# Second expert products of a mixture layer: three fp16 products of high and low parts in place of one fp32 product

### What is the reference?

```python
gates = _route(flat_x, Wr)            # expert 0 always, and the best of experts 1..7
out = jnp.zeros_like(flat_x)
for e in range(NUM_EXPERTS):
    h = jax.nn.silu(flat_x @ W1[e].T) * (flat_x @ W3[e].T)
    out = out + gates[:, e:e + 1] * (h @ W2[e].T)
```

### Which lines change?

The gated values and the second weights are split into fp16 high and low parts, and `down` becomes three fp16 products for each fp32 one, all summed in PSUM. On ScalarE each block gets two more copies (the high parts); on VectorE the product is written back into `silu`, and two subtractions give the low parts. The silu of the next block now waits for the low parts (`f_lo`), as they read the same tile. The seven routed second weights are split during the blocks of expert 0: high parts in blocks 3 to 9 (`down_hi`), low parts in blocks 4 to 10 (`down_lo`). The second weights of expert 0 no longer have a load of their own early on; they go through the staging slots as a ninth load and are split in the attention stage. The weights carry the factor WS, so the gates are divided by WS twice. The loops of the first expert on ScalarE and VectorE are unrolled.

```diff
-        w2_first = sb("w2_first", [P, FB, D])
+        w2_first = sb("w2_first", [P, 2, FB, D], F16)
-        hid = F.take([P, 2, FB, BW])
+        hid_hi = F.take([P, 2, FB, BW], F16)
+        hid_lo = F.take([P, 2, FB, BW], F16)
-        w2_sb = Z.take([P, E, FB, D])
+        w2_raw = Z.take([P, R, FB, D])
+        w2_sb = Z.take([P, R, 2, FB, D], F16)
-        NHALF = 2 * E
+        NHALF = 2 * E + 1
+        def split_weight(j, part):
+            if j == 2 * E:
+                return w2_first[:, part].rearrange("p f d -> p (f d)")
+            return w13h[:, j // 2, j % 2, part, :]
...
             def load_w(e):
+                if e < E:
...
+                else:
+                    sp.dma_start(wstage[:, e % 4, 0, :].rearrange("p (f d) -> p f d", d=D), w2[:, 0]
+                                 ).then_inc(S[f"stage_in{e % 4}"], 16)
-            sp.dma_start(w2_first[:], w2[:, 0]).then_inc(S["w2_first_in"], 16)
-                if n >= 7 and n % 2 == 1 and 4 + (n - 7) // 2 < E:
+                if n >= 7 and n % 2 == 1 and 4 + (n - 7) // 2 <= E:
-            sp.dma_start(w2_sb[:, 1:E], w2[:, 1:E]).then_inc(S["w2_in"], 16)
+            sp.dma_start(w2_raw, w2[:, 1:E]).then_inc(S["w2_in"], 16)
...
-            def silu_of(n):
+            def hidden_hi(n, u):
                 for half in range(2):
                     act.wait_ge(S["f_a"], 2 * n + half + 1)
-                    wait(act, S["f_h"], 2 * n + half - 1)
+                    wait(act, S["f_lo"], 2 * n + half - 1)
                     act.activation(silu[:, half, :], PS[:, 2 + 4 * half, :], ACT.Silu, scale=1.0 / WS
                                    ).then_inc(S["f_silu"], 1)
+                wait(act, S["f_y"], n - 1)
+                for half in range(2):
+                    act.wait_ge(S["f_h"], 2 * n + half + 1)
+                    act.activation(hid_hi[:, u, 2 * half:2 * half + 2, :].rearrange("p f t -> p (f t)"),
+                                   silu[:, half, :], ACT.Copy).then_inc(S["f_hi"], 1)
...
+            def down_hi(n):
+                if 0 <= n < R:
+                    act.wait_ge(S["w2_in"], 16)
+                    act.activation(w2_sb[:, n, 0].rearrange("p f d -> p (f d)"), w2_raw[:, n].rearrange("p f d -> p (f d)"),
+                                   ACT.Copy, scale=WS).then_inc(S["w2_hi"], 1)
...
-            loop(act, N0 // 2 - 1, first_expert)
-            silu_of(N0 - 2)
+            for n in range(N0 - 2):
+                hidden_hi(n, n % 2)
+                down_hi(n - 3)
+            hidden_hi(N0 - 2, 0)
...
             def hidden(n, u):
-                wait(dve, S["f_y"], n - 1)
                 for half in range(2):
                     dve.wait_ge(S["f_silu"], 2 * n + half + 1)
                     dve.wait_ge(S["f_b"], 2 * n + half + 1)
-                    dve.tensor_tensor(hid[:, u, 2 * half:2 * half + 2, :].rearrange("p f t -> p (f t)"),
-                                      silu[:, half, :], PS[:, 3 + 4 * half, :], ALU.mult).then_inc(S["f_h"], 1)
+                    dve.tensor_tensor(silu[:, half, :], silu[:, half, :], PS[:, 3 + 4 * half, :], ALU.mult
+                                      ).then_inc(S["f_h"], 1)
+                wait(dve, S["f_y"], n - 1)
+                for half in range(2):
+                    dve.wait_ge(S["f_hi"], 2 * n + half + 1)
+                    blocks = slice(2 * half, 2 * half + 2)
+                    dve.tensor_tensor(hid_lo[:, u, blocks, :].rearrange("p f t -> p (f t)"), silu[:, half, :],
+                                      hid_hi[:, u, blocks, :].rearrange("p f t -> p (f t)"), ALU.subtract
+                                      ).then_inc(S["f_lo"], 1)
...
+            def down_lo(n):
+                if 0 <= n < R:
+                    dve.wait_ge(S["w2_hi"], n + 1)
+                    part = [w2_sb[:, n, k].rearrange("p f d -> p (f d)") for k in range(2)]
+                    dve.scalar_tensor_tensor(part[1], w2_raw[:, n].rearrange("p f d -> p (f d)"), WS, part[0],
+                                             ALU.mult, ALU.subtract).then_inc(S["w2_lo"], 1)
...
-            loop(dve, N0 // 2 - 1, first_expert)
+            for n in range(1, N0 - 1):
+                hidden(n, n % 2)
+                add_first(n - 1, 1 - n % 2)
+                down_lo(n - 4)
...
             def down(n, u, weights):
-                pe.wait_ge(S["f_h"], 2 * n + 2)
+                pe.wait_ge(S["f_lo"], 2 * n + 2)
                 for t in range(BT):
+                    tok, y = slice(t * P, (t + 1) * P), PS[:, 4 + u, t * D:(t + 1) * D]
                     for f in range(FB):
-                        last = mm(PS[:, 4 + u, t * D:(t + 1) * D], hid[:, u, f, t * P:(t + 1) * P], weights[:, f, :],
-                                  f == 0, f == FB - 1)
+                        mm(y, hid_hi[:, u, f, tok], weights[0][:, f, :], f == 0, False)
+                        mm(y, hid_lo[:, u, f, tok], weights[0][:, f, :], False, False)
+                        last = mm(y, hid_hi[:, u, f, tok], weights[1][:, f, :], False, f == FB - 1)
                 last.then_inc(S["f_y"], 1)
...
-            pe.wait_ge(S["w2_in"], 16)
+            pe.wait_ge(S["w2_lo"], R)
```

More of the change, by code:

```diff
@@ L334, in load_w @@
             def load_w(e):
-                sp.dma_start(wstage[:, e % 4, :, :], w13[:, e:e + 1].rearrange("p o w f -> p (o w) f")
-                             ).then_inc(S[f"stage_in{e % 4}"], 16)
+                if e < E:
+                    sp.dma_start(wstage[:, e % 4, :, :], w13[:, e:e + 1].rearrange("p o w f -> p (o w) f")
+                                 ).then_inc(S[f"stage_in{e % 4}"], 16)
+                else:
+                    sp.dma_start(wstage[:, e % 4, 0, :].rearrange("p (f d) -> p f d", d=D), w2[:, 0]
+                                 ).then_inc(S[f"stage_in{e % 4}"], 16)
             sp.wait_ge(S["xl_ready"], 4)
@@ L628, in high_w @@
                     act.wait_ge(S[f"stage_in{e % 4}"], 16 * (e // 4) + 16)
-                    act.activation(w13h[:, e, w, 0, :], wstage[:, e % 4, w, :], ACT.Copy, scale=WS).then_inc(S["w_hi"], 1)
+                    act.activation(split_weight(j, 0), wstage[:, e % 4, w, :], ACT.Copy, scale=WS).then_inc(S["w_hi"], 1)
             def attend(i):
@@ L696, in y_copy @@
                                    scale=gate_sb[:, bass.ds(n * BT + t, 1)]).then_inc(S["y_sb"], 1)
-            def first_expert(i):
-                for v in range(2):
-                    silu_of(2 * i + v)
+            def down_hi(n):
[3 more added lines that the diff above has]
+                                   ACT.Copy, scale=WS).then_inc(S["w2_hi"], 1)
             def routed(i):
@@ L705, in routed @@
                     sorted_hi(n + 1, 1 - u)
-                    silu_of(N0 + n)
+                    hidden_hi(N0 + n, u)
                     y_copy(n - 1, 1 - u, i)
             act.wait_ge(S["w_lo"], NHALF)
-            loop(act, N0 // 2 - 1, first_expert)
-            silu_of(N0 - 2)
+            for n in range(N0 - 2):
+                hidden_hi(n, n % 2)
+                down_hi(n - 3)
+            hidden_hi(N0 - 2, 0)
             sorted_hi(0, 0)
-            silu_of(N0 - 1)
+            hidden_hi(N0 - 1, 1)
             sorted_hi(1, 1)
-            silu_of(N0)
+            hidden_hi(N0, 0)
             loop(act, NBLK // 2 - 1, routed, peel=2)
-            silu_of(N0 + NBLK - 1)
+            hidden_hi(N0 + NBLK - 1, 1)
             y_copy(NBLK - 2, 0, NBLK // 2 - 1)
@@ L759, in low_w @@
                     dve.wait_ge(S["w_hi"], j + 1)
-                    dve.scalar_tensor_tensor(w13h[:, e, w, 1, :], wstage[:, e % 4, w, :], WS, w13h[:, e, w, 0, :],
+                    dve.scalar_tensor_tensor(split_weight(j, 1), wstage[:, e % 4, w, :], WS, split_weight(j, 0),
                                              ALU.mult, ALU.subtract).then_inc(S["w_lo"], 1)
@@ L806, in _ @@
             link(dve.reciprocal(den, den2), "router")
-            dve.scalar_tensor_tensor(g0, rexp[:, :, 0], 1.0 / WS, den, ALU.mult, ALU.mult).then_inc(S["gates"], 1)
-            dve.scalar_tensor_tensor(rows[:, :, D + 1], ptop, 1.0 / WS, den, ALU.mult, ALU.mult).then_inc(S["gates"], 1)
+            dve.scalar_tensor_tensor(g0, rexp[:, :, 0], 1.0 / WS ** 2, den, ALU.mult, ALU.mult).then_inc(S["gates"], 1)
+            dve.scalar_tensor_tensor(rows[:, :, D + 1], ptop, 1.0 / WS ** 2, den, ALU.mult, ALU.mult).then_inc(S["gates"], 1)
             link(dve.tensor_tensor(eq, eq, cc("order").unsqueeze(1).broadcast_to([P, NCH, R]), ALU.mult), "router")
@@ L1036, in _ @@
             pe.wait_ge(S["dl_in"], 16 * 3)
-            pe.wait_ge(S["w2_first_in"], 16)
             pe.wait_ge(S["wo_ready"], 1)
@@ L1154, in down_first @@
                 wait(pe, S["dve_y"], BT * n - BT)
-                down(n, u, w2_first[:])
+                down(n, u, [w2_first[:, part] for part in range(2)])
             def down_routed(n, u, e):
@@ L1161, in down_routed @@
                     pe.wait_ge(S["y_sb"], BT * n - BT)
```

(2 more changed lines are left out.)

### What does the profiler show before the change?

The page is one execution under the profiler, slowest core; times in us unless marked ns, Lnnn a source line. Parts: engine busy times, 40 slices in busy tenths (PEclk is TensorE's granted clock), DMA queues, the critical chain, the costliest instruction groups (busy, mean ns, idle before and its releaser), DMA issues.

```text
span 388.9 us, 13404 instructions
## 1 busy us (share of the span) xinstructions
PE 344.3 (89%) x4922; PEld 284.7 (73%) x4922; DVE 211.5 (54%) x493; ACT 172.5 (44%) x390; POOL 234.7 (60%) x292
## 2 busy tenths in 40 slices
PE   1778896899989999999989999996799998999980
PEld 0767664466656677777779999996699997999970
DVE  5973570446998998778434444443244443444420
ACT  1344798245656655555443222231144443444430
POOL 5432050766999999999489992000066665666673
PEclk9999999557999999999999999999699999999996
DMA  9587049311355221222331000111144443444332
GB/s 228 204 265 258 0 126 166 104 45 46 104 127 150 67 64 51 61 69 69 103 139 42 27 27 27 30 39 39 32 53 60 57 65 45 56 66 60 29 33 21
DMA packets 47500, 31.62 MB, mean 81 GB/s; under 512 B 12542, under 2 KB 45182, under 8 KB 47198
## 3 DMA queue, kind: packets, MB, share of 16 engines
q1 hardware_dynamic: 39662, 22.94, 22.3%
q0 software_dynamic: 7504, 7.95, 11.6%
q10 hardware_dynamic: 288, 0.09, 0.1%
HBM read 18.17 MB, written 12.79 MB: 80 GB/s over the span
## 4 chain that ended last, share of the span: by engine, by line
PE 51%; POOL 24%; issue 13%; ACT 4%; DVE 2%; DMA 1%; SPq 1%; POOLq 1%; DVEq 0%; ACTq 0%
PE PS L951 49%; POOL out L540 17%; POOL C L506 2%; POOL xsort L458 2%; PE PS L967 2%; POOL C L500 1%; DMA dR<-lb_scr 1%; ACT C L566 1%; POOL C L509 1%; POOL C L514 1%; DVE rows L774 1%; POOLq L126 0%; ACT Z L578 0%; ACT L686 0%; ACT L617 0%
## 5 line engine op out<-in xcount | busy, mean ns | idle before, releaser
L540 POOL DMA_INDIRECT out<-F,ids x44 | 68.2, 1551 | 79.2 <-ACT F L695 72.2
L951 PE MATMUL PS<-C 64*32 64x64 f32 (+3 forms) x2816 | 88.4, 278 | 3.1 <-issue 2.0
L951 PEld LDWEIGHTS PS<-C 64*32 64x32 f32 (+3 forms) x2816 | 60.2, 124 | 29.9 <-issue 20.2
L910 DVE TENSOR_TENSOR F<-F,PS 128x512 f32<-128x512 f32 x76 | 52.1, 687 | 47.5 <-PE PS L951 31.9
L686 ACT ACTIVATE F<-PS 128x512 f32<-128x512 f32 x76 | 45.3, 598 | 63.9 <-PE PS L951 63.8
L951 PE MATMUL PS<-C,W 128*128 128x256 f16 (+1 forms) x530 | 63.8, 278 | 2.8 <-DVE C L903 1.4
L951 PEld LDWEIGHTS PS<-C,W 128*128 (+1 forms) x530 | 52.8, 100 | 10.2 <-issue 3.4
L643 ACT ACTIVATE C<-PS 128x512 f32<-128x512 f32 x64 | 38.2, 597 | 30.7 <-PE PS L951 27.2
L951 PE MATMUL PS<-xh,W 128*128 (+1 forms) x256 | 44.7, 273 | 1.7 <-DVE F L910 1.3
L951 PE MATMUL PS<-Z,F 128*128 x352 | 42.7, 275 | 0.0
L866 DVE TENSOR_TENSOR C<-C,PS 128x512 f32<-128x512 f32 x64 | 41.4, 680 | 0.6
(11 more groups left out here) (124 smaller groups left out, 517.7 us busy)
## 6 DMA issues: line engine op xcount, KB each, us to landing
F<-w SPq DMA_DIRECT2D x8, 512.0 KB, 4.5
xsort<-C POOLq DMA_DIRECT2D x1, 2860.0 KB, 8.7
C<-xsort SPq DMA_DIRECT2D x22, 130.0 KB, 2.2
x_sb<-x SPq DMA_DIRECT2D x8, 256.0 KB, 4.7
k_scr<-C SPq DMA_DIRECT2D x8, 256.0 KB, 2.5
C<-k_scr SPq DMA_DIRECT2D x32, 64.0 KB
C<-elb_scr SPq DMA_DIRECT2D x32, 64.0 KB, 2.2
out<-x_sb SPq DMA_DIRECT2D x16, 128.0 KB, 1.8
```

The source lines that it names most:

```text
L540: pool.indirect_dma_start(out, bass.IndirectOffsetOnAxis(ap=ids[:, k:k + 1], axis=0), ysb[:, n % 2, t, :], None, compute_op=ALU.add).then_ ...
L910: dve.tensor_tensor(hid[:, u, 2 * half:2 * half + 2, :].rearrange("p f t -> p (f t)"), silu[:, half, :], PS[:, 3 + 4 * half, :], ALU.mult) ...
L951: return pe.matmul(out_, lhsT, rhs, start=start, stop=stop)
```

### What were the times without the change?

| | us |
|---|---|
| median of 3 runs | 392.22 (389.83 to 393.06) |
| the profiled execution | 391.92 |
| its span, first to last instruction | 388.9 |
| TensorE busy in the span | 344.3 |
| VectorE busy | 211.5 |
| ScalarE busy | 172.5 |
| GpSimd busy | 234.7 |

### What did the forecast say?

TensorE was taken to bound the expert stages. 16.2 - 2.1 - 1.8 - 0.5 - 0.4 = 11.4 us, off 391.92 gives 380.5, and 0.3 more for the median 380.8; range 375.5 to 389.0.

### What happened to the run time?

The kernel now needs 3.4% less time.

| | before | after |
|---|---|---|
| median, 4 runs each on one chip | 391.02 (389.69 to 393.06) | 376.82 (374.78 to 379.47) |
| ratio, 95% interval | | 0.966 (0.962 to 0.971) |
| the profiled execution, and its span | 391.92, 388.9 | 376.87, 375.1 |
| mean granted TensorE clock, profiled execution | 0.951 | 0.950 |

The change gains 14.2 us. Predicted were 11.4 and 380.8; the time is inside the range and next to that of rival (1), 376.7. A few executions of some kernels ran some per cent longer than their others; medians and ratios leave them out.

A forecast was written before the change was run, and what follows sets the result against it.

The forecast's parts named there:

- rival (1): Holding costs nothing: GpSimd's power does not hold the port and waits are absorbed; gain 15.5 us, time 376.7; chance 0.18.
- TensorE is the bound and `down` gives 0.45 a block: Expert stages: 24 fp16 products at 55.9 ns take 1.34 us instead of 1.79; blocks fall to 3.96 and 4.18.
- Rival (5): Down products do not keep 55.9 ns but come at 112 ns; 32 us more than before, about 429; chance 0.03.
- Power holds the first low part, 2.1: First expert's start: GpSimd's 5.46 us power delays block 0's first low part to 201.6; cost 2.1 us, 0 if not held.
- VectorE late in blocks 4 to 10, 1.8: First expert: VectorE beside GpSimd needs 4.4 us a block against TensorE's 3.96; cost 1.8 us, bounds 0 and 6.
- Transition, 0.5 beyond the saving: Block 15: additions wait behind two low parts, starting 2.5 us after `down`, not 1.99; saving lost and 0.5 us more.
- Attention stage, 0.4: One more high part, low part and 256 KB load for expert 0's second weights; cost 0.4 us, between 0 and 0.87.
- 36 lie on the path: Of 38 down parts, all but numbers 15 and 37 were counted as saving 0.45 us each, 16.2 us gross.
- Tail: End: `down` 37 waits 2.5 us for product, high and low part, hidden behind GpSimd's four DMAs of 7.4 us.
- Rivals (2): Holding partly reaches the routed stage: each indirect DMA waits a third of a microsecond; 385 to 389, mid 386.5; chance 0.18.
- (4): GpSimd becomes the bound: each routed indirect DMA waits for a whole low part, 5.06 us a block; 399.3; chance 0.11.
- Rival (3): The stall at the first expert's start lets the clock fall to 1.2 GHz, an up part costing 2.6 us more; 383.4; chance 0.10.

The follow-up runs named there:

- the run with added streaming: Changed kernel with GpSimd's 32-column power replaced by five additions of 512 columns and a copy, leaving out the norm's factor; one run, 377.59 us.
- the run with early rows: Changed kernel with the load of the second pair of sorted row blocks moved ahead of the last two stores on SyncE's queue; 369.30 us, ratio 0.946.

### Why was the prediction right or wrong?

- **TensorE is the bound and `down` gives 0.45 a block**: right. 3.96 and 4.18 were forecast, 3.96 and 4.18 to 4.19 measured, with register addresses too. Rival (5) is out: 55.8 ns, where the earlier trace rows have 55.9. The Trainium skill's 81 ns (TensorE: Matmul & The Clock Gate, section Back-to-back issue gap) is not borne out by these runs; going by the row was right.
- **ScalarE**: right. High parts 630 ns (631 taken); 13.66 in 20 us, which hold the long block and 3.2 plain ones, are 3.3 a block against 3.4.
- **Power holds the first low part, 2.1**: wrong, 0. The step that failed is "I take 2.1, since rows 9 show a whole instruction waited out": the GpSimd operation in the earlier trace rows that was waited out is a subtraction over 512 columns with two inputs in SBUF, and such streaming over 512 columns (additions there) is what the run with added streaming showed to hold. The other bound, "0 if the power does not hold", was the one that came, and with it the sign that the prediction named for being wrong, a low part that runs through under the power.
- **VectorE late in blocks 4 to 10, 1.8**: mis-sized, 0. 0.82 for each held operation was too much. They took 729 ns, less with the overlap of neighbours, as GpSimd waits for VectorE more than the reverse; a block's sum came to 9.54 x 0.396 = 3.78 against the 4.35 of the forecast. It was close: with 0.7 more, VectorE sets the period.
- **Transition, 0.5 beyond the saving**: right in kind, 0.29 measured; the low parts explain it, as without those of the gated values the gap is 0.8 shorter.
- **Attention stage, 0.4**: can't be told. The up part of block 1 starts 0.55 later than before, but in the changed kernel and the variants that don't differ from it up to there its start lies between 196.12 and 200.39.
- **Second turn**: missed. "36 lie on the path" counted a block that is held by the register load; one minus term of 1.07. The row was in the trace of before (1.37 idle at 324.96), and a wait that another resource ends does not shorten with TensorE's work.
- **Tail**: the last low part is hidden, as forecast: the last DMA at 368.21 and 6.9 to the end, before 382.08 and 6.8. But the last two down parts gave 0.26 and not 0.90. Of the missing 0.64, 0.31 stands ahead of the last up part (down part at 355.68, up part at 357.33, 1.65 for 1.34). There the loop ends and two more registers are loaded. The loop makes the most of it: without the loop, and with the same load, 1.36 is left. In the kernel before, the same place has no wait (369.21 to 371.00, 1.79). Where the other 0.33 went is open.
- **The block at the low clock** gave 0.84 where 0.45 was counted, 0.39 more. This is chance: with the same products that block took 7.59 to 8.85 in the other traces that have the wait before it (7.78 here).

Together, on the span: 16.2 - 0.29 - 1.07 - 0.64 - 0.55 + 0.39 = 14.0, against 13.8. From the forecast's 11.4 it is + 3.9 for the two terms that did not come, + 0.2 and + 0.4 for transition and attention, and - 1.9 for what was missed (- 1.07 - 0.64 - 0.55 + 0.39). Rival (1) had 15.5 without those either. That the time, 376.82, is so near its 376.7 is chance: its gain was 1.3 too large, and it was taken off a median of 392.22, 1.2 above the one that four runs gave (391.02).

Rivals (2) and (4) fall: no routed period is over 4.19 but for the two with a wait of TensorE before or in them (7.78 and 6.78), and the 44 indirect DMAs average 1.552 (1.551 before). Rival (3) did not come here, as there was no stall; that a wait of 2.3 can bring the low clock is seen in the run with early rows.

### What carries over to other kernels?

Look for the form of an added product in the kernel's own trace before taking a rate from elsewhere; one stretch of 63 products forecast the gain per block to a hundredth of a microsecond. Before multiplying a saving by the number of blocks, list the blocks whose period is already longer than the plain one: each is held by something else (a queue, a register load), and does not shorten. When an engine goes from half to 95% busy and nothing waits, the change is free, but the next operation there is not: 0.7 us more a block cost 6.4 us in the first expert.

### What did the runs show of the hardware?

- Of two GpSimd operations with the same name, `tensor_tensor` over SBUF, the one that streams 512 columns lengthened a pair of VectorE subtractions from 1.29 to 2.98, and the power over 32 columns, five times as long as one of them, not at all.
- When VectorE issues two-input operations in pairs, GpSimd is the one that waits (603 to 790 ns, single ones 1.56); a low part went to 943 ns at most.
- Loading registers of TensorE's sequencer from SBUF holds the products behind it by 1.0 to 2.5 for 11 values and 1.85 for 21, and cost more than the loop around them (0.2; 0.3 at its end).
- After waits of 2.3 of the same kind the granted clock stayed at 1.00 in the changed kernel and fell to 0.50 in the one with early rows; which it will be could not be read from the wait alone.
